# State-space heads: B-C products in four column groups of 32 keys, each over the queries it reaches

## The edit

Each tile's product becomes four matmuls: 32 keys as weights, written to one group of 32 partitions of the bank, with only those queries of the tile that are not before the keys (128, 96, 64 and 32 columns). In every second tile the four blocks of keys are written in reversed order, so that partitions 0 to 31 hold the last 32 keys. What is multiplied with the products follows that order: the mask has a second form with reversed blocks of rows, the values and sums of the odd tiles are laid out in it in the stage before (four matmuls with the identity in place of one transpose, and a reordered triangle), and the two banks are cleared once, since part of them is no longer written.

```diff
@@ stage_mid @@
+KEYS = 4
+KEY = P // KEYS
...
-        tri = sb("tri", [P, 2, P])
+        tri = sb("tri", [P, 3, P])
...
                         for n in range(TPC):
-                            last = nc.tensor.transpose(pv[v % 2][:, n * P:(n + 1) * P],
-                                                       valT[:, v % 2, n * P:(n + 1) * P], ident[:])
+                            at = slice(n * P, (n + 1) * P)
+                            if n % 2 == 0:
+                                last = nc.tensor.transpose(pv[v % 2][:, at], valT[:, v % 2, at], ident[:])
+                                continue
+                            for g in range(KEYS):
+                                keys = slice(at.start + g * KEY, at.start + (g + 1) * KEY)
+                                to = slice(P - (g + 1) * KEY, P - g * KEY)
+                                last = nc.tensor.matmul(pv[v % 2][to, at], valT[:, v % 2, keys], ident[:],
+                                                        start=True, stop=True, skip_group_check=True)
...
-                nc.tensor.matmul(pcum, tri[:, 0, :], ld_tok[:], start=True, stop=True)
+                for odd in range(2):
+                    nc.tensor.matmul(pcum[:, odd:NT:2, :], tri[:, 2 * odd, :], ld_tok[:, odd:NT:2, :], start=True,
+                                     stop=True)
@@ stage_ssm_heads @@
-        mask = sb("mask", [P, P])
+        mask = sb("mask", [P, 2, P])
...
+                    if n == 0:
+                        pe.wait_ge(cleared, 2)
                     for i in range(TPC):
-                        o = slice(i * P, (i + 1) * P)
-                        last = nc.tensor.matmul(pcb[n % 2][:, o], bT[:, n % 2, o], cT[:, n % 2, o],
-                                                start=True, stop=True)
+                        for g in range(KEYS):
+                            at = (KEYS - 1 - g if i % 2 else g) * KEY
+                            keys = slice(i * P + g * KEY, i * P + (g + 1) * KEY)
+                            reach = slice(keys.start, (i + 1) * P)
+                            last = nc.tensor.matmul(pcb[n % 2][at:at + KEY, reach], bT[:, n % 2, keys],
+                                                    cT[:, n % 2, reach], start=True, stop=True,
+                                                    skip_group_check=True)
                     last.then_inc(cb_done, 1)
...
-                    nc.vector.tensor_tensor(masked[:, n % 2, :].rearrange("p (i l) -> p i l", l=P),
-                                            cumrow[:, n % CUMS, :].rearrange("p (i l) -> p i l", l=P),
-                                            mask[:].unsqueeze(1).broadcast_to([P, TPC, P]), ALU.add
+                    nc.vector.tensor_tensor(masked[:, n % 2, :].rearrange("p (q l) -> p q l", l=S),
+                                            cumrow[:, n % CUMS, :].rearrange("p (q l) -> p q l", l=S),
+                                            flat(mask[:]).unsqueeze(1).broadcast_to([P, BPC, S]), ALU.add
                                             ).then_inc(dec_masked, 1)
...
+                for k in range(KD):
+                    dve.wait_ge(sums_out[k], B)
+                for bank in pcb:
+                    nc.vector.memset(bank[:], 0.0).then_inc(cleared, 1)
@@ layouts @@
+    turned = np.arange(P).reshape(KEYS, KEY)[::-1].reshape(-1)
+    out["tri"] = np.stack([low.T, low & ~np.eye(P, dtype=bool), low.T[:, turned]], axis=1).astype(np.float32)
...
+    out["mask_turned"] = np.stack([masked, masked[turned, :]], axis=1).astype(np.float32)
```

More of the change, by code:

```diff
@@ L2087, in stage_ssm_heads @@
         state_done, state_out, x_loaded = chip.sem("state_done"), chip.sem("state_out"), chip.sem("x_loaded")
-        pick_set = chip.sem("pick_set")
+        pick_set, cleared = chip.sem("pick_set"), chip.sem("cleared")
         def place(n):
@@ L2122, in _ @@
                     weights(i)
-                sp.dma_start(mask[:], ins["mask_turned"][:, 0:P]).then_inc(loaded, 16)
+                sp.dma_start(mask[:], ins["mask_turned"]).then_inc(loaded, 16)
                 sp.dma_start(skip[:], ins["skip"]).then_inc(loaded, 16)
@@ L2848, in layouts @@
     out["rate_log"] = bcast(a["L1_attn_A_log"])
-    out["tri"] = np.stack([low.T, low & ~np.eye(P, dtype=bool)], axis=1).astype(np.float32)
+    turned = np.arange(P).reshape(KEYS, KEY)[::-1].reshape(-1)
+    out["tri"] = np.stack([low.T, low & ~np.eye(P, dtype=bool), low.T[:, turned]], axis=1).astype(np.float32)
     masked = np.where(low.T, 0.0, -BIG)
-    out["mask_turned"] = np.concatenate([masked, np.zeros((P, P))], axis=1).astype(np.float32)
+    out["mask_turned"] = np.stack([masked, masked[turned, :]], axis=1).astype(np.float32)
     out["skip"] = a["L1_attn_D_param"].reshape(NC, P).T
```

## The program it belongs to

```
def chunk(h, inp):
    val_c, B_c, C_c, ld_c = inp
    cum = jnp.cumsum(ld_c, axis=1)
    cumh = cum.transpose(0, 2, 1)
    diff = jnp.where(mask, cumh[:, :, :, None] - cumh[:, :, None, :], -jnp.inf)   # causal
    CB = jnp.einsum('blhn,bmhn->bhlm', C_c, B_c)
    M = CB * jnp.exp(diff)
    Y = M @ val_ch + jnp.einsum('blhn,bhdn,blh->bhld', C_c, h, jnp.exp(cum)) + Dh * val_ch
    ...
```

## The kernel as it stood

| | |
|---|---|
| time, median of 3 | 1333.83 us (1332.15 to 1338.57) |
| profiled execution: its own time, its span | 1337.34 us, 1335.5 us |
| TensorE matmul busy | 1154.5 us (86%) |
| TensorE weight load busy | 963.0 us (72%) |
| VectorE / ScalarE / GpSimd busy | 854.5 / 621.4 / 364.3 us |
| mean granted clock of TensorE | 0.924 |
| products of B and C (L2238) busy, 1024 records | 135.3 us |

### Its profile

How to read it: one execution, slowest core, us unless ns; L and a number is a source line. 1 busy time by engine, 2 the same in 40 slices (tenths; PEclk the granted TensorE clock), 3 DMA queues, 4 the chain that set the end, 5 groups by cost and what they waited for, 6 DMA issues and landing times. The chain is left out here.

```text
span 1335.5 us, 25310 instructions
## 1 busy us (share of the span) xinstructions
PE 1154.5 (86%) x9088; PEld 963.0 (72%) x9088; DVE 854.5 (64%) x2158; ACT 621.4 (47%) x1420; POOL 364.3 (27%) x460
## 2 busy tenths in 40 slices
PE   6569997377699978668699999999999999999895
PEld 5446775265698966556468888888888888888775
DVE  6467896857466666766465666666666666664474
ACT  5434554123234433556444545554455545553564
POOL 3331231377202546771241023002300230000120
PEclk9769999569799989778799999999999999999898
DMA  7748873222698762452332243223432332221001
GB/s 175 174 130 225 224 202 131 115 95 95 221 406 326 270 221 87 131 177 87 117 105 86 83 108 106 82 85 107 115 136 85 107 110 80 83 85 68 1 17 48
DMA packets 77961, 177.21 MB, mean 133 GB/s; under 512 B 12614, under 2 KB 26182, under 8 KB 75270
## 3 DMA queue, kind: packets, MB, share of 16 engines
q1 hardware_dynamic: 71564, 158.54, 37.4%
q0 software_dynamic: 6272, 17.05, 4.2%
HBM read 114.26 MB, written 61.08 MB: 131 GB/s over the span
## 5 line engine op out<-in xcount | busy, mean ns | idle before, releaser
L2311 ACT ACTIVATE decay<-masked,negcum 128x128 f32<-128x128 f32 x512 | 164.0, 391 | 240.5 <-issue 155.9
L2227 PE MATMUL joint<-xh,w_high 128*128 128x512 f32 x512 | 211.6, 413 | 1.4 <-POOL wl L2168 1.4
L2416 DVE COPY cT<-joint 128x512 f32<-128x512 f32 x128 | 88.4, 690 | 177.2 <-PE joint L2227 177.2
L2227 PE MATMUL joint<-xh,wl 128*128 128x512 f32 x512 | 200.6, 392 | 0.0
L2227 PE MATMUL joint<-xl,w_high 128*128 128x512 f32 x512 | 199.7, 390 | 0.0
L2238 PEld LDWEIGHTS pcb<-cT,bT 128*128 128x128 f32 x1024 | 134.5, 191 | 10.6
L2238 PE MATMUL pcb<-cT,bT 128*128 128x128 f32 x1024 | 135.3, 275 | 0.0
L2165 POOL TENSOR_TENSOR w_high<-w_in,none 128x512 fp32r<-128x512 f32 x32 | 34.8, 1087 | 319.3 <-DMA w_in<-in_w_bc 225.9
L2227 PEld LDWEIGHTS joint<-xh,w_high 128*128 128x128 f32 x512 | 96.5, 189 | 22.2 <-issue 4.8
L2227 PEld LDWEIGHTS joint<-xh,wl 128*128 128x128 f32 x512 | 96.1, 188 | 21.0
L2227 PEld LDWEIGHTS joint<-xl,w_high 128*128 128x128 f32 x512 | 96.6, 189 | 15.3
(11 more groups left out here) (384 smaller groups left out, 2695.5 us busy)
## 6 DMA issues: line engine op xcount, KB each, us to landing
cumrow<-ssm_cum SPq DMA_DIRECT2D x128, 256.0 KB, 3.2
slots_in<-blank SPq DMA_DIRECT2D x16, 1024.0 KB, 5.3
rows<-slots_in SPq DMA_DIRECT2D x32, 512.0 KB, 5.3
slots_out<-spare SPq DMA_DIRECT2D x32, 512.0 KB, 3.9
weights<-in_expert_quads SPq DMA_DIRECT2D x16, 768.0 KB, 8.4
w_in<-in_w_bc SPq DMA_DIRECT2D x32, 256.0 KB, 3.6
qk_parts<-parts SPq DMA_DIRECT2D x32, 192.0 KB, 2.3
stack<-qk_parts SPq DMA_DIRECT2D x32, 192.0 KB, 5.3
```

Of the source, the lines that this page charges most:

```text
L2227: last = nc.tensor.matmul(bank[:], w[:, j, col:col + P], a[:, k, c * CHUNK:(c + 1) * CHUNK], start=(m == 0), stop=(m == len(parts) - 1))
L2311: last = nc.scalar.activation(decay[:, n % 2, o], masked[:, n % 2, o], ACT.Exp, bias=negcum[:, c * TPC + i, head:head + 1])
L2416: nc.vector.tensor_copy(cT[:, n % 2, :], pcT[:]).then_inc(c_out, 1)
```

## Measured

The edit hardly moved the run time (+0.33%).

The changed kernel takes 1340.98 us (median of 14 runs), the kernel before, run beside it, 1336.46 us: ratio 1.0033, 95% interval 1.0018 to 1.0048. It is slower by about 4.5 us. The profiled execution after has a span of 1339.2 us. A few executions of these kernels fall into a slower state, and since ratios and intervals are taken from fast executions alone, a ratio can differ a little from the quotient of the two medians beside it.

What follows compares the result with a forecast made beforehand. TensorE was taken to bound the kernel; 28 us of mode changes, 10 of products and about 2 of clearing and turning values gave 1374 us, lowered to 1360 because narrow records should be somewhat quicker, range 1320 to 1377.

Steps and rivals of the forecast that it cites:

- TensorE bounds the loop, so its time goes straight into the end: Head loop, 700 to 1200 us: TensorE is always busy, so its change per head step counts 128 times.
- The 32 narrow products stay at about 0.89 us, at 27.8 ns a record: Products of each step: record pace, not query count, sets the time; 0.08 us more than 0.81, 10 us over 128 steps.
- Changing between full array and column groups costs 0.29 us, 96 times more than before, 28 us: Around each step's products: going in and out costs 0.29 us, now in every step instead of every fourth, adding 28 us.
- Clearing two banks and turning the values add about 2 us: Clearing two banks and the extra products that turn values: about 2 us together.
- The way to the other side that the prediction named: Products cost only their queries, 0.51 us: saves 39 us against 28 of changes, about 1325 us; faster by over 0.5%: 0.21.

## Afterwards

### Why the prediction was wrong

The main cause of the measured +4.5 us: the loop of heads, which the change was aimed at, gained only 4.3 us (532.7 to 528.4 us), since going in and out of column groups took back most of what the narrower products saved; and the stage before it grew by 6.3 us (143.8 to 150.1), since the values of every second tile had to be turned by column-group matmuls too. With the values turned by plain transposes again the kernel took 1331.24 us beside 1333.40 before (ratio 0.998); with that turning alone it took 1343.76 us (ratio 1.0066). (Both kernels leave values and products of odd tiles in different orders, so they show times and nothing else.) Loop and stage leave +2.0 us in the profiles; 1.5 us more arose ahead of the changed code, and the last microsecond isn't placed.

**TensorE bounds the loop, so its time goes straight into the end: right.** The time of a step went as its TensorE records did in every run, and in the loop of the changed kernel TensorE was busy for 513 of 517 us.

**The 32 narrow products stay at about 0.89 us, at 27.8 ns a record: wrong, and this is the step that failed.** The prediction took the pace of the outputs' records (32 in 0.89 us before the change) for the pace at which loads and matmuls can follow one another. But the outputs all have 128 queries, so those 27.8 ns are just as well about a quarter of one full-width record (0.81 us for 8, 101 ns each), and the rows couldn't tell the two apart. With the change 32 records are over after 0.58 us, 18 ns each. The run without reversal settles which of the two it was: with the first 32 keys of every tile in the same group, the 0.70 us to the next projection became 0.99 us and the kernel took 1365.95 us. The four column groups work side by side, and the batch goes by the queries of the fullest group: 512 before and without reversal, 320 with it, at 1.5 ns for each that differs. A rest of 0.07 us above 320 queries at the pace of the whole products isn't explained. The saving is (0.81 - 0.58) = 0.23 us a step as seen where no way out follows, instead of a loss of 0.08 (0.89 for 0.81): 0.31 x 128 = 40 us. The prediction's terms added to 1374 us, 40 above the kernel before (1333.83 us by the three runs then known); it went down to 1360 by judgement. With this term put right they give 1334, no change, and with 4 us more for the values, as below, +4, where +4.5 was measured. That 1341 lies near the middle of the stated range of 1320 to 1377 is luck: the full sum missed by 33 us, the judgement took 14 of them back, and the range also had to hold a rival on the other side; only 0.12 of the chances were on a change within 0.5%, which is what was measured.

**Changing between full array and column groups costs 0.29 us, 96 times more than before, 28 us: right in the changed kernel.** With one tile of four made in column groups with all its queries, which saves nothing, the kernel took 1369.28 us, 35 us more than before, so there it cost more than the 28. A step there shows 0.31 us more in the products and 0.05 to 0.08 us more in the 12 projections that follow. In the changed kernel it is 0.09 us on the way in, 0.12 on the way out and 0.07 in the projections behind it (6 us over the loop, summed from the starts of all of them), 0.28 together; that a part lies in the projections was not seen in advance. The weight loads idle 0.36 us ahead of the products. The Trainium skill (TensorEngine Tiling (Array Packing), Key Properties) says that changing the tiling mode, not only the tile, drains the engine; by that rule each way in and each way out pays, and the trace agrees: 0.32 instead of 0.23 us from the last projection to the first product, and 0.70 us to the next projection where 0.58 us suffice if outputs in the same mode follow.

Together: a plain step behind another one took 2.59 + 0.23 + 0.81 = 3.63 us before (12 projections, gap, products) and takes 2.66 + 0.32 + 0.70 = 3.68 us after. 64 such steps lose about 3 us. The 32 plain steps behind outputs, whose projections were slower already, go from 3.67 to 3.64 us (2.62 in the projections after) and gain 1 us. In the 32 steps that also make outputs, the way in and out was paid already: products and outputs take 2.01 us for 2.43, less 0.09 for the gap ahead and 0.07 for the projections, 0.26 x 32 = 8 us gained. The sum is a gain of 6 us, of which the loop as a whole shows 4.3; some single steps near its start are longer after the change (one takes 3.36 us for 2.58 from the products to the next projection). Nearly all of the gain is in every fourth step.

**Clearing two banks and turning the values add about 2 us: mis-sized, it is over 6.** The prediction counted the extra products, but not that each tile turned in groups lies between two whole transposes, nor that the clock is low there. Before, two blocks of four tiles took 1.62 us from the first transpose to what follows:

```profile
565.57 1.97 PE L1648 MATMUL pv<-ident,valT 128*128 128x128 f32 x8 [1.20 <-ACT valT L1775]
567.19 0.78 PE L1635 MATMUL pin<-xh,wh 128*128 128x512 f32 x1
```

One block alone takes 1.98 us after, both with TensorE granted 1.2 GHz, its lower level. Ten of the 16 blocks run at that level; at the upper one, 2.4 GHz, a block takes 1.23 us. With the two whole transposes first and the split ones after, the same work took 1.63 us a block, the stage 145.3 instead of 150.1 us, and the kernel 1334.31 us beside 1335.30 before. Of the 6.3 us of extra stage 4.8 thus hang on the order, which halves the times that a block goes in and out of the groups; the rest is the work and the one way in and out that each block still has. Clearing the banks and reordering the triangle are about 0.2 us of it, by the kernel with plain transposes (stage 144.0 us). The profiles also differ by 1.5 us ahead of the changed code, which is no part of this.

**The way to the other side that the prediction named**, that records cost only their queries, with 0.51 us for the products and 1325 us in all, is nearly what happened in the products. It was given a fifth of the chances, since only equal widths could be seen. Even it came out 16 us too low: the batch took 0.58 instead of 0.51 us (9 us over 128 steps), the values 4 us more than counted, and the kernel before itself came out 2.6 us higher over 14 runs than over the first three.

### What to carry to other kernels

In these runs skipping work by column groups pays by the columns of the fullest group, not by the sum, so unequal blocks must be spread over the groups; but each pair of steps from the full array to groups and back costs 0.2 to 0.4 us, so it pays where the neighbours are in groups already, or where many such matmuls stand together. When a layout is changed for one product, count also what the producers of its partners must now do. When the nearest row fits two rules, as 27.8 ns did here, the forecast should be split between the two and not put on one.

### What the runs showed of the hardware

- Float32 records of 32 weight columns in four column groups can follow at 18 ns on average (32 in 0.58 us); equal ones of 128 queries need 27.8 ns.
- Projections on the full array that follow column-group work are slower, although they are the same 12 matmuls: 2.62 to 2.67 us from first to last start, against 2.59 us behind whole products. How much depends on what goes ahead in no way that these runs make plain: 2.67 us behind balanced products or one tile in groups, 2.62 behind unbalanced products, 2.62 to 2.66 behind outputs. It appears with 14 records (one tile in groups) as with 32, so it doesn't come from their number; why it lasts over several matmuls was not found.
- One way in and one way out cost 0.21 us in the gaps of a plain step of the changed kernel (0.32 instead of 0.23 us in, 0.70 instead of 0.58 us out), and 0.31 us in the kernel with one tile of four in groups, where the way in lies between products. Why the two differ is open.
- Matmul records in column groups don't always start in program order: with all widest blocks in one group, three records of the outputs started at 909.22 us, before the last record of the products at 909.31.
